# Graph network kernel: edge counts in four bits, one eviction per two chunk pairs, and the edge products set behind the sums of messages

**Profile.** The page is one execution under the profiler, slowest core; times in us unless marked ns, Lnnn a source line. Parts: engine busy times, 40 slices in busy tenths (PEclk is TensorE's granted clock), DMA queues, the critical chain, the costliest instruction groups (busy, mean ns, idle before and its releaser), DMA issues.

```text
span 3477.2 us, 50546 instructions
## 1 busy us (share of the span) xinstructions
PE 2926.3 (84%) x16327; PEld 2198.7 (63%) x16327; DVE 2074.2 (60%) x3653; ACT 1152.8 (33%) x1739; POOL 1639.0 (47%) x1582
## 2 busy tenths in 40 slices
PE   3867888988888888888887788888889999999995
PEld 2555655656556656556655556565678888888884
DVE  7555556555555556555556565566489984445445
ACT  1222222222222222222222222222566665445442
POOL 6676666666666666667666667664000000000000
PEclk9778778677787777877878887878899999999998
DMA  5333444334343343443344334443123333332333
GB/s 187 104 94 107 108 108 108 107 108 107 107 109 107 108 108 106 110 107 108 107 107 110 105 107 108 108 107 91 66 112 127 141 128 145 145 128 114 140 145 94
DMA packets 201842, 394.81 MB, mean 114 GB/s; under 512 B 43093, under 2 KB 156544, under 8 KB 196208
## 3 DMA queue, kind: packets, MB, share of 16 engines
q1 hardware_dynamic: 149746, 278.04, 23.7%
q0 software_dynamic: 50176, 102.50, 12.8%
q10 hardware_dynamic: 1662, 10.97, 0.8%
HBM read 286.56 MB, written 104.78 MB: 113 GB/s over the span
## 4 chain that ended last, share of the span: by engine, by line
PE 64%; DVE 17%; issue 10%; another core or an unknown queue 6%; ACT 2%; DMA 1%; DVEq 1%; SPq 0%; ACTq 0%
PE psA L839 19%; PE psE L811 12%; PE psE L945 11%; PE psA L945 10%; PE psS L825 8%; DVE z L1097 6%; DVE work L1077 2%; DVE z L1089 2%; DVE wide L1230 2%; DVE onehot L1083 1%; PE psS L828 1%; PE psA L836 1%; DMA adjacency<-work 1%; PE psA L916 1%
## 5 line engine op out<-in xcount | busy, mean ns | idle before, releaser
L648 POOL DMA_INDIRECT work<-in_x_flat,idx x1568 | 1631.3, 1040 | 769.2 <-issue 424.8
L839 PE MATMUL psA<-z 128*128 128x490 bf16 x3136 | 974.4, 446 | 219.7 <-issue 216.7
L686 ACT ACTIVATE work<-psA 128x490 uint16 x784 | 428.8, 579 | 1790.9 <-PE psA L839 1001.7
L1097 DVE TENSOR_SCALAR z<-iota_c,key,scale 128x980 bf16<-128x980 f16 x1568 | 749.9, 540 | 21.8 <-DVE z L1089 0.5
L1077 DVE TENSOR_TENSOR work<-psE,work 128x1024 f32<-128x1024 f32 x196 | 240.0, 1225 | 855.7 <-remote 533.0
L839 PEld LDWEIGHTS psA<-z 128*128 128x128 bf16 x3136 | 295.1, 109 | 603.7 <-issue 485.2
L811 PEld LDWEIGHTS psE<-we,work 65*128 65x128 f32 x3136 | 509.4, 245 | 69.7 <-issue 49.7
L811 PE MATMUL psE<-we,work 65*128 65x128 f32 x3136 | 505.6, 330 | 27.3 <-DVE work L1077 27.3
L825 PE MATMUL psS<-onehot,work 128*128 128x72 f32 x3136 | 484.5, 321 | 8.1 <-issue 8.0
L825 PEld LDWEIGHTS psS<-onehot,work 128*128 128x128 f32 x3136 | 479.6, 241 | 9.2 <-issue 9.2
L945 PE MATMUL psE<-wide,halves 128*128 128x500 f32 (+1 forms) x2058 | 447.7, 375 | 7.8 <-ACT halves L764 6.5
(11 more groups left out here) (168 smaller groups left out, 1157.7 us busy)
## 6 DMA issues: line engine op xcount, KB each, us to landing
counts<-adjacency SPq DMA_DIRECT2D x36, 3062.5 KB, 10.0
adjacency<-work SPq DMA_DIRECT2D x784, 122.5 KB
work<-in_edge_cols SPq DMA_DIRECT2D x196, 256.0 KB
work<-in_x_flat,idx POOLq DMA_INDIRECT x1568
counts<-adjacency SPq DMA_DIRECT2D x3, 1592.5 KB, 6.2
acc<-in_x_cols ACTq DMA_DIRECT2D x1, 3136.0 KB, 22.8
xn<-in_x_rows ACTq DMA_DIRECT2D x1, 3136.0 KB
x_spill<-xn SPq DMA_DIRECT2D x12, 256.0 KB, 2.3
```

The costliest lines, as they stand in the source:

```text
L648: gp.indirect_dma_start(gath[0:size(g), g % R, j, :], None, x_flat[:, :], bass.IndirectOffsetOnAxis(ap=idx[0:size(g), g, j:j + 1], axis=0) ...
L686: act.activation(full[:, p % SLOTS, :], ring[:, bass.ds(at, HC)], ACT.Copy).then_inc(evac_ok, 1)
L839: mm = pe.matmul(ring[:, bass.ds(at, HC)], lows[:, (k // J) % 2, k % J, :], hot[:, k % RB, HC * half:HC * half + HC], start=(k < 1), stop= ...
L1097: ve.tensor_scalar(hot[:, k % RB, :], iota_c[:, :], key[:, k:k + 1], scale[:, k:k + 1], ALU.is_equal, ALU.mult).then_inc(chunk_ok, 1)
```

**Timings so far.**

| what | before |
|---|---|
| time, median of 3 runs | 3473.21 us (3466.39 to 3473.25) |
| the profiled execution | 3478.96 us, span 3477.2 us |
| TensorE matmul busy | 2926.3 us, 84% of the span |
| VectorE busy | 2074.2 us, 60% |
| GpSimd busy | 1639.0 us, 47% |
| ScalarE busy | 1152.8 us, 33% |
| DMA | 394.81 MB, 114 GB/s |
| chain that ended last | TensorE 64%, VectorE 17%, issue 10% |

**Computes.**

```python
# first half: message = relu(edge + source row), summed at the destination
e = edge_feats @ W_e + b_e
m = relu(e + node_feats[src])
agg = segment_sum(m, dst, num_segments=n)
h = agg + (1.0 + eps) * node_feats
z = relu(batch_norm(h @ W1 + b1)) ; x = layernorm(x + z @ W2 + b2)
# second half: three layers over the same edges, with self loops
deg = segment_sum(ones, dst) ; norm = dinv[src] * dinv[dst]
for W, b in ((W0, b0), (W1, b1), (W2, b2)):
    h = relu(segment_sum((h @ W)[src] * norm[:, None], dst) + b)
x = layernorm(x + h)
```

**Patch.** A count takes four bits in place of a byte. A column of the one-hot row now stands for four destinations, told apart by a scale of 1, 16, 256 or 4096, so the one-hot row has 490 columns in place of 980 and a block matmul 245 in place of 490. One PSUM bank holds two blocks side by side; ScalarE evicts both, as int32, once for two chunk pairs. VectorE then splits the low 16 bits of each number into two halves of bytes with a mask and a shift, and SyncE stores two blocks with one DMA. The order of the bytes in memory changes, so the loads of the layers and the widening read another layout, and the check sum of the counts takes one sum in place of two. The rings change: one-hot rows 16 to 32, low one-hots 2 to 4, edge features 3 to 2, stored slots 4 to 3, and four slots of evicted numbers are new. On TensorE the edge product of group s+2 stands between the window sum and the chunk pairs of step s.

```diff
-DP = D // 2
+DP = D // 4
+HQ = HP // 2
-RB = 16
-RE = 3
+RB = 32
+LB = 4
+RE = 2
+BEHIND = 2
+TAKEN = 4
-SLOTS = 4
+SLOTS = 3
...
# SyncE
-            def store(p, at):
-                sp.wait_ge(evac_ok, p + 1)
-                if p >= 1:
-                    sp.wait_ge(stored[(p - 1) % SLOTS], 16 * ((p - 1) // SLOTS + 1))
-                sp.dma_start(adj[:, bass.ds(at, 1), :].rearrange("p a n -> p (a n)"), full[:, p % SLOTS, :].bitcast(U8)
-                             ).then_inc(stored[p % SLOTS], 16)
+            def store(w, at):
+                sp.wait_ge(apart_ok, w + 1)
+                if w >= 1:
+                    sp.wait_ge(stored[(w - 1) % SLOTS], 16 * ((w - 1) // SLOTS + 1))
+                sp.dma_start(adj[:, bass.ds(at, 2), :].rearrange("p a n -> p (a n)"),
+                             full[:, w % SLOTS, :, :, :].rearrange("p b h n -> p (b h n)").bitcast(U8)).then_inc(stored[w % SLOTS], 16)
...
# ScalarE
-            def evacuate(p, at):
-                act.wait_ge(chunk_mm, p + 1)
-                if p >= SLOTS:
-                    act.wait_ge(stored[p % SLOTS], 16 * (p // SLOTS))
-                act.activation(full[:, p % SLOTS, :], ring[:, bass.ds(at, HC)], ACT.Copy).then_inc(evac_ok, 1)
+            def evacuate(w, at):
+                act.wait_ge(chunk_mm, w + 1)
+                if w >= TAKEN:
+                    act.wait_ge(apart_ok, w - TAKEN + 1)
+                act.activation(taken[:, w % TAKEN, :], ring[:, bass.ds(at, 2 * HC)], ACT.Copy).then_inc(evac_ok, 1)
...
-                for i in range(HP):
-                    if i == 1 and s + 1 < G:
-                        rectify(s + 1)
-                    evacuate(HP * s + i, at[i])
+                if s + 1 < G:
+                    rectify(s + 1)
+                for i in range(HQ):
+                    evacuate(HQ * s + i, at[i])
...
# TensorE
                 pe.wait_ge(chunk_ok, 2 * p + 2)
-                if p >= 3:
-                    pe.wait_ge(evac_ok, p - 2)
-                if p >= 1:
-                    pe.matmul(ring[:, FREE_COL:][:, bass.ds(clear_at, 1)], ...)
+                w = p // 2
+                if p % 2 == 0 and w > BEHIND:
+                    pe.wait_ge(evac_ok, w - BEHIND)
+                pe.matmul(ring[:, FREE_COL:][:, bass.ds(clear_at, 1)], ...)
                 for k in (2 * p, 2 * p + 1):
                     for half, at in enumerate((even_at, odd_at)):
-                        mm = pe.matmul(ring[:, bass.ds(at, HC)], ...)
-                mm.then_inc(chunk_mm, 1)
+                        mm = pe.matmul(ring[:, HC * half:][:, bass.ds(at, HC)], ...)
+                if p % 2 == 1:
+                    mm.then_inc(chunk_mm, 1)
...
                 window(s)
+                if s + 2 < G:
+                    edge_product(s + 2, 0, J)
                 for i in range(HP):
                     chunk_pair(HP * s + i, at[i], at[HP + i], at[2 * HP + i])
-                if s + 2 < G:
-                    edge_product(s + 2, 0, J)
...
# VectorE
+            def take_apart(w):
+                ve.wait_ge(evac_ok, w + 1)
+                if w >= SLOTS:
+                    ve.wait_ge(stored[w % SLOTS], 16 * (w // SLOTS))
+                to, fro = full[:, w % SLOTS, :, :, :], taken_low[:, w % TAKEN, :, :]
+                ve.tensor_scalar(to[:, :, 0, :], fro, NIBBLES, None, ALU.bitwise_and)
+                ve.tensor_scalar(to[:, :, 1, :], fro, 4, NIBBLES, ALU.logical_shift_right, ALU.bitwise_and).then_inc(apart_ok, 1)
...
                 if s + 1 < G:
                     add_rows(s + 1)
                     window_hot(s + 1)
+                    if s >= 1:
+                        take_apart(2 * (s - 1))
                     low_hots(s + 1)
                     for i in range(4):
                         chunk_hot(J * (s + 1) + i)
...
                 add_window(s, at)
+                if s >= 1:
+                    if s + 1 == G:
+                        take_apart(2 * (s - 1))
+                    take_apart(2 * (s - 1) + 1)
...
# widening of the counts, first layer
-                    for par in range(2):
-                        ins = ve.tensor_scalar(every_other(to, par), every_other(fro, par), 1.0, None, ALU.mult, ALU.add,
-                                               accum_out=csum[:, par, 0, q:q + 1])
-                    ins.then_inc(wide_ve, 1)
+                    ve.tensor_scalar(to, fro, 1.0, None, ALU.mult, ALU.add, accum_out=csum[:, 0, q:q + 1]).then_inc(wide_ve, 1)
```

More of the change, by code:

```diff
@@ L38 @@
 MAGIC = 12582912.0
+NIBBLES = 0x0F0F
+ONE_BITS = 127 * 2.0 ** 23
+FIELD_BITS = 4 * 2.0 ** 23
 FREE_COL = 500
@@ L68, in build @@
     NBLK = cdiv(N, D)
-    LOOPS = NBLK * DP
+    LOOPS = NBLK * D
     NPR = cdiv(E, 2 * P)
@@ L76, in build @@
     NB8 = cdiv(NT, 8)
-    assert G == GF + 1 and REST % P == P // 2 and NBLK * D <= NP and 2 * HP == J and NT % PC == 0 and HC <= FREE_COL and F == P
-    assert FE == P // 2 and H == 2 * P and 0 < G1 < P and CH - NCHK == XB and GF * J < NCHK <= CH and J == 8 and HC <= FREE_COL
+    assert G == GF + 1 and REST % P == P // 2 and NBLK * D <= NP and 2 * HP == J and NT % PC == 0 and 2 * HC <= FREE_COL and F == P
+    assert FE == P // 2 and H == 2 * P and 0 < G1 < P and CH - NCHK == XB and GF * J < NCHK <= CH and J == 8 and RB % J == 0
     hws = nc.dram_tensor("hws_scratch", (NP, F), F32)
     x1s = nc.dram_tensor("x1_spill", (NP, F), F32)
-    tscr = nc.dram_tensor("table_scratch", (2 * P, 5 * HP), I32)
+    tscr = nc.dram_tensor("table_scratch", (2 * P, 4 * HP), I32)
     adj = nc.dram_tensor("adjacency", (P, NBLK + 8, HB), U8)
@@ L110, in build @@
         b2r = sb("b2r", [P, F])
-        flag = sb("flag", [P, 6])
-        sums = sb("sums", [1, 3])
+        flag = sb("flag", [P, 4])
+        sums = sb("sums", [1, 1])
         flag_i = sb("flag_i", [1, 2], I32)
-        csum = sb("csum", [P, 2, 2, NCB * PIECES])
+        csum = sb("csum", [P, 2, NCB * PIECES])
         dinv_c = sb("dinv_c", [P, NT])
@@ L128, in build @@
         back = sb("back", [P, 2, HP])
-        tenth = sb("tenth", [P, 2, 2, HP])
-        fifth = sb("fifth", [P, 2, HP])
+        second = sb("second", [P, 2, ROWP])
         odd = sb("odd", [P, 2, HP])
-        bank = sb("bank", [P, 4, 2, HP])
-        wrap = sb("wrap", [P, 4, 2, HP])
+        bank = sb("bank", [P, 2, 3 * HP + HQ])
+        round_of = sb("round_of", [P, 2, 3 * HP + HQ])
         basei = sb("basei", [1, G], I32)
@@ L142, in build @@
         low2 = sb("low2", [P, CH], F16)
-        work = sb("work", [P, 8160])
+        work = sb("work", [P, 9574])
         xn_at = here()
@@ L161, in build @@
         dst_s = zf[:, 6208:6208 + CH].rearrange("p (g j) -> p g j", j=J).bitcast(I32)
-        raw_q = zf[:, 7776:7776 + CH]
-        half_c = zf[:, 0:CH]
-        raw_hi = zf[:, 0:CH].bitcast(I32)
+        ten_f = zf[:, 0:CH]
+        ten_c = zf[:, 0:CH].bitcast(I32)
+        unit_c = zf[:, 7776:7776 + CH].bitcast(I32)
+        spare_c = dst_c
+        scale_i = scale[:, :].bitcast(I32)
+        raw_hi = ten_c
         diag = zf[:, 9856:9856 + 2 * P].rearrange("p (t e) -> p t e", t=2)
-        tabi = zf[:, 10112:10112 + 10 * HP].rearrange("p (t k) -> p t k", t=2).bitcast(I32)
+        tabi = zf[:, 10112:10112 + 8 * HP].rearrange("p (t k) -> p t k", t=2).bitcast(I32)
         tab = zf[0:3, 10192:10192 + G * 3 * HP].bitcast(I32)
         hot = zf[:, 0:RB * HC].bitcast(BF16).rearrange("p (r n) -> p r n", r=RB)
-        lows = zf[:, RB * HC:RB * HC + 2 * J * P // 2].bitcast(BF16).rearrange("p (s q n) -> p s q n", s=2, q=J)
+        lows = zf[:, RB * HC:RB * HC + LB * J * P // 2].bitcast(BF16).rearrange("p (s q n) -> p s q n", s=LB, q=J)
         full_at = 4096 + RE * J * P
-        full = work[:, full_at:full_at + SLOTS * HC // 2].bitcast(U16).rearrange("p (s n) -> p s n", s=SLOTS)
+        full = work[:, full_at:full_at + SLOTS * 2 * HC].bitcast(U16).rearrange("p (s b h n) -> p s b h n", s=SLOTS, b=2, h=2)
+        taken_at = full_at + SLOTS * 2 * HC
+        taken = work[:, taken_at:taken_at + TAKEN * 2 * HC].bitcast(I32).rearrange("p (s n) -> p s n", s=TAKEN)
+        taken_low = taken.bitcast(U16).rearrange("p s (b n two) -> p s b n two", b=2, two=2)[:, :, :, :, 0]
+        assert taken_at + TAKEN * 2 * HC <= 9574 and RB * HC + LB * J * P // 2 <= 10112
         wide_at = dead_at
@@ L230, in build @@
         evac_ok = sem("evac_ok")
+        apart_ok = sem("apart_ok")
         stored = [sem(f"stored{i}") for i in range(SLOTS)]
@@ L566, in _ @@
             for i in range(2):
-                sp.dma_start(tab[1 + i:2 + i, 0:G * HP].rearrange("r (g i) -> r g i", i=HP),
-                             tscr[0:G, (3 + i) * HP:(4 + i) * HP].rearrange("g (r i) -> r g i", r=1)).then_inc(tab_in, 16)
+                sp.dma_start(tab[1 + i:2 + i, 0:G * HQ].rearrange("r (g i) -> r g i", i=HQ),
+                             tscr[0:G, 3 * HP + i * HQ:3 * HP + (1 + i) * HQ].rearrange("g (r i) -> r g i", r=1)).then_inc(tab_in, 16)
             sp.wait_ge(tab_in, 48)
```

(109 more changed lines are left out.)

32 lines of the change are left out of this document (15 added, 17 removed).

**Effect.** New time over old: 1.0145, so slower.

The change makes the kernel a little slower: 3525.74 us (median of 9, 3506.95 to 3534.84) against 3473.91 us, a ratio of 1.0145 with a 95% interval of 1.0123 to 1.0166. That is clear of the noise and under 2%. The profiled execution has a span of 3541.5 us; at 3543.3 us it is 17.6 us above the median, so differences read from it are somewhat larger than those of the medians.

The account below looks back on a forecast made before the run. The prediction took TensorE to bound the edge loop, with GpSimd's gathers next at 2056 us against 2358, about 302 us less. 3473 - 302 = 3171, so it forecast 3170 us, between 3080 and 3320.

Parts of the forecast that it names:

- TensorE bounds the loop, at 12.03 us a group: Edge loop: TensorE was read as the bound of its even pace, 12.03 us a group, about 2358 of 3473 us.
- 10.5 us of gathers a group is the next floor, below TensorE's 12: Edge loop, GpSimd: next bound after TensorE; eight gathers of 1040 ns plus 271 ns issue each, 2056 us in all.
- the new order adds no work and removes waits, so it was put at no cost: Edge loop, TensorE: edge products ahead of chunk pairs remove the message sum's waits on TensorE and add no work.
- the sizes of the saved and added work: Edge loop, a group: TensorE gains up to 2.5 us, VectorE's one-hot rows 2 us less, taking nibbles apart about 2.4 more.
- the 302 forecast: Edge loop: about 302 us less, from 2358 us to the 2056 us of GpSimd's gathers.
- the way to the other side: Edge loop, VectorE: idle time stays, work grows 0.9 us, step 12.9 us, kernel about 3640 us; slower had chance 0.10.

**Why the prediction was wrong.**

The forecast was 3170 us, between 3080 and 3320; measured were 3525.74 us, 1.45% more than before.

**The main cause.** TensorE's work does not pace the edge loop; GpSimd's gathers do, together with the late posts of TensorE that are seen only with all gathers in. With one gather a group in place of eight the old kernel falls from 3474.73 to 2792.14 us and the changed one to 2543.08 us. GpSimd's 1568 gathers, their issue and the waits between groups took 2400.5 us before and take 2472.2 us after, while the rest of the span is 1076.7 and 1069.3 us. The change took work from TensorE, and its new order of TensorE made the gathers longer: 1040 ns became 1128 ns, 137 us over the loop. Of these 65 us are hidden, since GpSimd's idle time fell from 769.2 to 704.1 us. With the edge products put back behind the chunk pairs, and nothing else, a gather is back at 1037 ns and the kernel at 3460.58 us, 0.41% below the kernel before. With the new order alone in the old kernel the time is 0.71% up. So the four bits alone gain 0.4%, and the order costs 0.7% with counts in bytes but 1.9% with counts in four bits. The larger part of the loss comes only from the two together; which of the four-bit kernel's parts, its longer rings of one-hot rows or its take-apart (the mask and shift on VectorE), makes the order dearer was not tested one by one, save that moving one take-apart gives 25 us back.

**Step: TensorE bounds the loop, at 12.03 us a group. It failed.** The prediction took it from three engines that were released within 0.1 us at 1621.8 us and all waited for semaphores of TensorE. They did. But the window sum that VectorE and GpSimd waited for had ended, by its record, near 1617 us, and the first chunk matmuls behind it, for ScalarE, near 1618 us. The release came 0.7 us behind the end of a gather and not behind a matmul. In the old kernel 187 of 196 posts (updates of a semaphore that let the waiting engine go on) of the window sums come more than 1 us behind the end of the matmul, 4.2 us on average; with one gather a group in place of eight a single one does, and the same work of TensorE goes through in 8.7 us a step. An engine that bounds a loop does not let it shrink by that much when another one's work is cut.

**Step: 10.5 us of gathers a group is the next floor, below TensorE's 12. It failed.** The estimate of 8 x 1311 ns = 10.5 us was right for the old gathers: GpSimd was close to the bound already. The rest of the old loop was GpSimd's own wait between groups, 344 us (769.2 less 424.8 us of issue) or 1.8 us a group, which the prediction expected to vanish with a faster TensorE. It went only to 252 us (704.1 less 452.1), or 1.3 us a group, because posts were still late. And the gathers were taken as fixed at 1040 ns: with 1128 ns and their issue, eight take 11.3 us, so that a group takes 12.6 us where 10.5 had been forecast.

**Step: the new order adds no work and removes waits, so it was put at no cost. It failed.** Undone in the changed kernel it gives back 65 us, from 3525.74 to 3460.58 us.

**Step: the sizes of the saved and added work. It held in part, off the path.** TensorE's chunk matmuls fell by 351 us where up to 487 had been allowed for, but its busy time as a whole by 206 us only, as other matmuls took longer at a lower granted clock. VectorE's one-hot rows fell by 1.0 us a group where 2 had been put down, and its take-apart costs 1.8 us a group (185.6 us for the mask, 411 ns x 392 for the shift, over 196 groups) where 2.4 had been. Without full gathers the change is worth 249 us. That this is near the 302 forecast is luck: there the old kernel's evictions wait 896 us for its stores, of which the change has half as many, and the changed kernel has VectorE busy for 784 of 800 us.

**Step: the way to the other side. It failed as put.** It let VectorE keep its idle time of 5.1 us a group, as waits for evictions and stores, and its work grow by 0.9 us, to 3640 us (its own terms, 2.4 less 2, give 0.4). VectorE's idle time did stay at 5.0 us a group, but the wait for evictions and stores ahead of the mask is 118 us over the loop. The wait that grew is the window add's for TensorE's late post, 594 us over the loop, and the loss came in the gathers.

**Why the new order makes gathers longer.** This much the trace shows, for the four-bit kernel. In the old kernel 90 of 195 steps, from window add to window add, lie within 11.8 and 12.4 us. In the changed one 96 are under 9 us and 77 over 15: some steps at TensorE's and VectorE's own speed, and then a standstill of up to 22 us in which GpSimd fills all its buffers and a post of TensorE is late. In the quick steps VectorE works without a pause, and gathers beside it take up to 3.3 us: 93 take over 2 us, 89 of them in quick steps, against 7 in the old kernel and 9 with the order undone. Over 0.945 us each, the gathers of the quick steps spend 197 us in the changed kernel and 19 us in the old one, while the sum over all steps grows from 140 to 280 us. With the order undone 9 steps are under 9 us, so the early edge product is what lets the quick steps happen in the four-bit kernel; by which wait it does so was only argued. With one of the two take-aparts moved out of that stretch, 25 us come back. In the kernel with counts in bytes the new order brings no quick steps (17 against 16), and its 36 ns more a gather come in the other steps; why is open.

What VectorE does beside a gather matters by kind. In the old kernel, gathers that start while VectorE is idle take 946 ns (667 of them), beside the message sum, which has one operand in PSUM, 961 ns (179), beside the two one-hot compares of two SBUF operands 1140 and 1142 ns (129 and 121), and beside the one-hot rows 1175 ns (350). Each gather is counted by what VectorE runs when it starts; many last into the next instruction. The Trainium skill, in "GPSIMD Engine Reference", section 8 (Key points), says that GpSimd shares its SBUF interfaces with VectorE and contends with instructions that have two SBUF inputs or run in a two-port mode. The trace agrees for the compares with two SBUF inputs (about 1140 against 946 ns); which instructions ran in a two-port mode no run here shows.

**Not the cause: the clock.** TensorE's granted clock, a mix of its levels of 1.2 and 2.4 GHz, fell from 0.77 to 0.69 in the middle of the loop (600 to 1800 us), which would fit a kernel that loses its gain to a slower TensorE. But with the order undone it is 0.64 and the kernel is faster, and with one gather a group it is 0.88. So the clock does not rank the kernels. The Trainium skill, in "TensorE: Matmul & The Clock Gate", part 1, says that the low level is the default and activity lifts it; the trace agrees, with 0.98 in the old kernel without its full gathers, where TensorE is no longer held up, against 0.77 with them.

**Not the cause: edge features arriving late.** TensorE's matmuls waited 52 us for them between 600 and 1800 us of the changed kernel, but without their later loads the changed kernel takes 3527.16 us on another chip, 2.3% above the kernel before there (3447.58 us).

**Left open.** Why TensorE's posts and its issue are held. That full gathers are needed for it is shown by cutting them; whether by GpSimd's issuing or by the transfers of the rows, and by which path, is not. Gathers back to back are not enough: in the changed kernel 86 posts come in time amid them. There VectorE is busy for 90% of the last 3 us of a window sum whose post is in time, and for 77% where it is late, so its pauses may play a part; no run varied them alone.

**What to carry to other kernels.**

When several engines are released at one moment by an engine, compare that moment with the end of the work that should have released them: a gap of microseconds means that something else holds the release. For each engine add up its work of one step and the gaps between its instructions that no wait explains. Here that was 10.5 of 12.03 us for GpSimd, although it is busy for only 47% of the whole span; its busy and idle time together prove nothing, as for every engine they add up to the loop. Before cutting the work of the engine that looks fullest, cut the suspected other load in a trial, here seven gathers of eight, and see whether the time moves, and then look what limits the trial kernel before its gain is taken for the change's.

**What the runs showed of the hardware.**

- With eight indirect gathers a group, 187 of 196 posts of TensorE's window sums come over 1 us late in the old kernel, 4.2 us on average; with one gather a group 1 of 196 is. In the changed kernel, where VectorE works without a pause in the quick steps, 88 of 196 are late and 86 of the others come in time with gathers back to back. In the stretch shown the post is 22 us late, and TensorE's instructions come singly, 0.7 or 1.4 us apart.
- The median gather of 128 rows takes 0.945 to 0.947 us in all six kernels with full gathers, with 0.305 us to the next. Beside busy VectorE instructions on SBUF, gathers of 1.1 to 3.3 us are seen; one gather near 175 us of the span takes 7 to 8.4 us in each. In the changed kernel with one gather a group, where VectorE is busy for 784 of 800 us, the mean is 1.696 us.
- Halving a matmul's columns from 490 to 245 took a chunk matmul's mean record from 446 to 353 ns only, in a loop where the granted clock fell; with one gather a group, at clocks of 0.98 and 0.88, from 375 to 309 ns.
